# Four-bit weights read in their stored layout and turned on TensorE, single f32 products outside the FFN, and an order list for each engine

### Which function is being tuned?

```python
x = LN(x + A(x))                       # x is (4, 512, 256); A: softmax(x^T x) over the channels, applied to x
w = (q - 7.5) * repeat(scale, 64)      # 4-bit codes; one scale for 64 values along the input axis
y1 = x @ w_up.T + b_up + x @ up_a @ up_b            # 256 -> 1024, LoRA of rank 16
y2 = relu(y1) @ w_down.T + b_down + relu(y1) @ down_a @ down_b
x = LN(x + y2)
xs = (roll(x, -T/2) @ W_shift.T) * g + x * (1 - g)  # g = sigmoid(gate)
xn = LN(xs) * gamma + beta
k, v = xn @ W_key.T, xn @ W_value.T
wkv = exp(-u * sigmoid(k)) * v;  state = state * w + wkv   # scan over time
x = LN(x + states @ W_output.T)
x = LN(x + top-2 of 8 experts (gelu FFN, width 128) + shared gelu FFN)
```

### What was edited?

- Codes are sent as they are stored (output rows on partitions), all in one tensor of eight chunks; the scales are 64 columns of the constants and are applied along the free axis, on VectorE for all chunks (`deq`).
- The LoRA product opens the PSUM area of a chunk, and `join` adds the turned chunk to it by four f32 products with the identity. ScalarE copies the high part from PSUM, VectorE subtracts for the low part.
- `up` applies the second relu in place in PSUM, and VectorE subtracts from there; three banks instead of two take turns.
- Attention, shift and key/value products are single f32 products, each turn of theirs one copy on one engine. The FFN and the experts keep split products.
- The norm's epsilon goes into the statistics instead of a step of its own.
- Expert weights have a stage of their own; both parts are fetched once the eight joins are done.
- PLAN becomes one list for each engine; several steps have another place.

```diff
+FOLDS = (("up", 0), ("up", 1), ("dn", 0), ("up", 2), ("dn", 1), ("up", 3), ("dn", 2), ("dn", 3))
-PLAN = """ ... """                  # one list for all engines
+PLAN = {
+    "pe": """
+    warm.0.6 lora.0 lora.1 energy.0 energy.1 energy.2 energy.3 xT.0 xT.1 join.0 xT.2 xT.3 lora.2 lora.3 PT.0 PT.1 join.1 attn.0 attn.1
+    join.2 attn.2 attn.3 join.3 x1T.0 x1T.1
+    up.0 up.1 up.2 up.3 down.0 lora.4 join.4 up.4 down.1 lora.5 join.5 up.5 down.2 up.6 down.3 lora.6 join.6 up.7 down.4 x1T.2 x1T.3
+    lora.7 join.7 down.5 up.8 up.9 down.6 down.7 up.10 up.11 centre down.8 up.12 y2T.0 y2T.1 down.9 up.13 shift.1 shift.0 down.10 up.14
+    down.11 y3T.1 y3T.0 up.15 down.12 kv.0 rbc.0 down.13 down_last.0 down_last.1
+    y2T.2 y2T.3 warm.1.2 shift.3 shift.2 y3T.3 y3T.2 warm.2.4 kv.1 rbc.1 warm.2.4 resid.4.0 resid.4.1 warm.2.6
+    outp.0 outp.1 warm.2.7 x3T.0 x3T.1 warm.2.3 logits.0 eup_high.0 logits.1 eup.0 eup.1
...
+    "act": """
+    softmax.0 softmax.1 xT.0 soft_scale.0 soft_scale.1 xT.2 hi.0 PT.0 hi.1 hi.2 hi.3 x1T.0 x1T.1 up.0 up.1 gate_consts up.2 up.3
+    hi.4 up.4 hi.5 up.5 up.6 hi.6 up.7 x1T.2 x1T.3 hi.7 up.8 up.9 b2_high up.10 up.11 moe.0.0 y2T.0 up.12 moe.0.1 up.13 keep_scale.0
+    moe.1.0 up.14 y3T.1 y3T.0 up.15 moe.1.1 kv_copy.0 kv_tanh.0 kv_exp.0 gate_hi moe.2.0
+    y2T.2 y2T.3 keep_scale.2 y3T.3 y3T.2 moe.2.1 kv_copy.1 kv_tanh.1 kv_exp.1 gelu_table moe.3.0 moe.3.1 moe.4.0 moe.4.1
+    x3T.0 x3T.1 eup.0 eup.1 gating eparts.0 eparts.1 eup.2 eup.3 gT eup.4 eparts.2 eup.5 eparts.3 eup.6 eparts.4 eup.7 eparts.5 eup.8
...
+    "dve": """
+    deq.0 softmax.0 softmax.1 deq.1 soft_recip.0 soft_recip.1 xT.1 soft_scale.0 soft_scale.1 xT.3 lo.0 PT.1 lo.1 deq.2
+    ln_sum.1.0 ln_sum.1.1 ln_aggr.1.0 ln_aggr.1.1 deq.3 ln_apply.1.0 ln_apply.1.1 lo.2 x1T.0 x1T.1 lo.3
+    ln_sum.1.2 ln_sum.1.3 ln_aggr.1.2 ln_aggr.1.3 deq.4 up.0 deq.5 up.1 ln_apply.1.2 ln_apply.1.3 up.2 lo.4 up.3 deq.6 up.4 lo.5 deq.7 up.5
...
+    "pool": """
+    consts ln_rstd.1.0 ln_rstd.1.1 with_bias.0 with_bias.1 gate_consts l1_fold with_bias.2 with_bias.3 moe.0.0 moe.0.1 ln_rstd.2.0 moe.1.0
+    ln_rstd.3.0 moe.1.1 gate_lo ln_rstd.2.1 moe.2.0 ln_rstd.3.1 moe.2.1 b2_split moe.3.0 moe.3.1 moe.4.0 moe.4.1 ln_rstd.4.0
+    ln_rstd.5.0 ln_rstd.5.1
...
 @block.sync
-            sp.dma_start(wq[:, :, 0:512].bitcast(I32), d_upq[:, :, 0:512]).then_inc(ld_upq[0], 16)
-            load_scales(sp, 0, 1)       # and the other codes and scales
+            for i in range(4):
+                at = slice(2 * i * FOLD, 2 * (i + 1) * FOLD)
+                sp.dma_start(stage[:, at].bitcast(I32), d_q[:, at]).then_inc(ld_q[i], 16)
...
-            for n in range(8):
-                sp.wait_ge(deq_done[n], 1)
+            sp.wait_ge(join_ps, 8)
             sp.dma_start(mup.rearrange("p u t h -> p (u t h)"), d_mup).then_inc(ld_mup, 16)
-
-            sp.wait_ge(fold_lo, 8)
             sp.dma_start(mdn.rearrange("p u d -> p (u d)"), d_mdn).then_inc(ld_mdn, 16)
 @block.gpsimd
-            def deq(n): ...             # chunks 1 and 3
-            def fold_low(n): ...
-                at = slice(h, h + 1) if n >= 4 else slice(2 * h, 2 * h + 2)
-                g.tensor_tensor(rstd[n][:, at], veps[n][:, at], mhalf[:, 0:at.stop - at.start], ALU.pow).then_inc(ln_r[n], 1)
+                at = slice(h, h + 1) if n == 5 else slice(2 * h, 2 * h + 2)
+                g.tensor_tensor(rstd[n][:, at], mv[n][:, at, 1], mhalf[:, 0:at.stop - at.start], ALU.pow).then_inc(ln_r[n], 1)
 @block.scalar
             act.dma_start(cols[:], d_cols).then_inc(ld_cols, 16)
+            act.dma_start(lora, d_lora).then_inc(ld_lora, 16)
             a.preload_act_table(ACT.Exp)
...
-                a.activation(rbuf[r][:], Ub[n % 2][:, 0:HALF], ACT.Relu, bias=bias).then_inc(hid_r, 1)
-                a.activation(r_hi[r][:], Ub[n % 2][:, 0:HALF], ACT.Relu, bias=bias).then_inc(hid_hi, 1)
+                a.activation(r_hi[r][:], u_bank(n), ACT.Relu, bias=bias).then_inc(hid_hi, 1)
+                a.activation(u_bank(n), u_bank(n), ACT.Relu, bias=bias).then_inc(hid_r, 1)
 @block.vector
             def deq(n):
+                dve.wait_ge(ld_cols, 16)
+                dve.wait_ge(ld_q[n // 2], 16)
+                w = stage[:, n * FOLD:(n + 1) * FOLD].rearrange("p (a b) -> p a b", b=BLOCK)
+                scale = cols[:, C_SCALE + 8 * n:C_SCALE + 8 * n + 8].rearrange("p (a b) -> p a b", b=1)
+                v.scalar_tensor_tensor(out=w, in0=w.bitcast(I32), scalar=-7.5, in1=scale.to_broadcast((P, 8, BLOCK)),
+                                       op0=ALU.add, op1=ALU.mult).then_inc(deq_done, 1)
+            def fold_low(n):
+                dve.wait_ge(fold_hi, n + 1)
+                v.tensor_tensor(fold_into(n, 1), fold_area(n), f32(fold_into(n, 0)), ALU.subtract).then_inc(fold_lo, 1)
...
 @block.tensor
             def lora_step(n):
+                kind, c = FOLDS[n]
                 pe.wait_ge(ld_lora, 16)
...
+                for i in range(2):
...
+                    mm(fold_area(n)[:, i, :], a, b, start=i == 0, stop=False, skip_group_check=True)
+            def join(n):
...
+                pe.wait_ge(deq_done, n + 1)
+                for i in range(2):
+                    for j in range(2):
+                        op = mm(fold_area(n)[:, j, i * P:(i + 1) * P], folded(n)[:, i, j * P:(j + 1) * P], ident,
+                                start=False, stop=i == 1 and j == 1, skip_group_check=True)
+                op.then_inc(join_ps, 1)
             def attn(s):
...
-                    op = three(presum(1, s), xT_hl, PT_hl, (slice(None), j, tok(s)), (slice(None), j, slice(None)),
-                               j == 0 and s != 3, j == DT - 1)
+                    op = mm(presum(1, s), xT[:, j, tok(s)], PT[:, j, :], start=j == 0, stop=j == DT - 1, skip_group_check=True)
...
 host
+    q = np.stack([(up_q if kind == "up" else dn_q)[:, c] for kind, c in FOLDS], axis=1).reshape(P, 8 * FOLD)
+    scales = np.stack([(up_s if kind == "up" else dn_s)[:, c] for kind, c in FOLDS], axis=1).reshape(P, 64)
+    cols[:, C_SCALE:C_SCALE + 64] = scales
```

More of the change, by code:

```diff
@@ L43 @@
 C_B1 = C_BUP + HT
-N_COLS = C_B1 + NU
+C_SCALE = C_B1 + NU
+N_COLS = C_SCALE + 64
+FOLD = 512
 L_UPA, L_UPB, L_DNA, L_DNB, N_LORA = 0, D, D + H, D + 2 * H, 2 * D + 2 * H
 W_SH, W_KV, W_WO, W_GW, N_L1 = 0, DT * D, DT * D + DT * P, DT * D + DT * P + D, DT * D + DT * P + D + DT * E
[L52 to L73, removed]
@@ new lines, in steps, with nth @@
+def steps(text):
+    words = (word.split(".") for word in text.split())
+    return [(name, *map(int, args)) for name, *args in words]
+ORDER = {engine: steps(text) for engine, text in PLAN.items()}
+TURNS = ("xT", "PT", "x1T", "y2T", "y3T", "x3T")
+BANK_TURNS = [[s for s in ORDER["pe"] if s[0] in TURNS and s[0] != "PT" and s[1] % 2 == i] for i in range(2)]
+def nth(engine, step, same=0, names=None):
+    names = names or step[:1]
+    kin = [s for s in ORDER[engine] if s[0] in names and s[1:1 + same] == step[1:1 + same]]
+    return kin.index(step) + 1
@@ L94, in build_program, with run @@
+def run(engine, ops):
+    for name, *args in ORDER[engine]:
+        ops[name](*args)
+FOLDS = (("up", 0), ("up", 1), ("dn", 0), ("up", 2), ("dn", 1), ("up", 3), ("dn", 2), ("dn", 3))
 def build_program():
@@ L125, in f32 @@
             return ap.bitcast(F32)
[L127 to L131, removed]
+        Tb, Ub, Db, Mb = [[ctx.enter_context(nc.psum_tensor(n + str(i), [P, 512], F32)) for i in range(2)] for n in "TUDM"]
+        ring_banks = Ub + Mb[:1]
+        fold_banks = Ub + Db + [Tb[0], Db[1], Tb[1], Db[1]]
         gbc_banks = Tb + [Mb[1], Mb[0]]
@@ L140, in build_program @@
         ex_k = x[:].rearrange("p s d -> p (s d)")[:, T:2 * T]
-        xT_hl = pair("xT", [P, DT, T])
+        xT = sb("xT", [P, DT, T])
         nmx, esum, erec = sb("nmx", [P, DT]), sb("esum", [P, DT]), sb("erec", [P, DT])
@@ L145, in build_program @@
         wkv = prob[:].rearrange("p t d -> p (t d)")
[L146 to L155, removed]
+        PT = sb("PT", [P, DT, D])
+        stage = sb("stage", [P, 2 * NU * D])
+        mup = stage[:, 0:NU * D].rearrange("p (u t h) -> p u t h", u=NU, t=DT)
+        mdn = stage[:, NU * D:2 * NU * D].rearrange("p (u d) -> p u d", u=NU)
         mup_hl, mdn_hl = pair("mup", [P, NU, DT, P]), pair("mdn", [P, NU, D])
@@ L178, in build_program @@
         kvr = l1[:, W_KV:W_WO].rearrange("p (t s) -> p t s", t=DT)
-        sh_hl = pair("shift_w", [P, DT, D])
+        gw = l1[:, W_GW:N_L1].rearrange("p (t e) -> p t e", t=DT)
         kvg = sb("kvg", [P, DT, P])
-        kv_hl = pair("kv_w", [P, DT, P])
         gw_parts = sb("gate_w", [P, DT, 2 * E], F32R)
@@ L189, in build_program @@
         mean_w = sb("mean_w", [P, P])
-        y3T_hl = x1T_hl
+        y3T = sb("y3T", [P, DT, T])
         states = sb("states", [P, T])
         x3 = sb("x3", [P, 2, D])
-        x3T_hl = PT_hl
+        x3T_hl = [part[:, :, 0:HALF] for part in x1T_hl]
         b2 = sb("b2", [GR, D])
@@ L206, in build_program @@
```

(111 more changed lines are left out.)

333 lines of the change are left out of this document (124 added, 209 removed).

### What does the profiler show before the change?

How to read it: one execution, slowest core, us unless ns; L and a number is a source line. 1 busy time by engine, 2 the same in 40 slices (tenths; PEclk the granted TensorE clock), 3 DMA queues, 4 the chain that set the end, 5 groups by cost and what they waited for, 6 DMA issues and landing times.

```text
span 110.1 us, 2141 instructions; the slowest of 8 cores (106.5 to 110.1 us)
## 1 busy us (share of the span) xinstructions
PE 83.6 (76%) x532; PEld 69.3 (63%) x532; DVE 69.9 (63%) x174; ACT 49.5 (45%) x116; POOL 47.9 (43%) x55
## 2 busy tenths in 40 slices
PE   4549663850599979996889949867958899999930
PEld 1048413610488969985889938764722699899920
DVE  4000327605859999799758999899557554457462
ACT  4000306400257954797099746446750255466200
POOL 6200077470749932599049962876923000000030
PEclk9999999999558999999999999999999999999997
DMA  0989999999700000949100000000000000000002
GB/s 6 229 140 170 202 217 237 214 251 241 178 21 0 9 0 15 368 129 379 69 0 0 3 0 6 0 0 3 0 0 0 9 0 0 0 0 6 0 0 95
DMA packets 3106, 8.80 MB, mean 80 GB/s; under 512 B 365, under 2 KB 775, under 8 KB 2823
## 3 DMA queue, kind: packets, MB, share of 16 engines
q1 hardware_dynamic: 2775, 8.16, 28.8%
q10 hardware_dynamic: 320, 0.51, 2.4%
HBM read 8.41 MB, written 0.26 MB: 79 GB/s over the span
## 4 chain that ended last, share of the span: by engine, by line
PE 32%; DMA 21%; DVE 17%; issue 11%; SPq 8%; ACT 6%; POOL 2%; DVEq 1%; ACTq 0%; POOLq 0%
DMA stage_s<-d_dn_scale 14%; PE D L822 9%; PE U L1056 7%; DMA stage_q<-d_moe_dn 7%; SPq L301 4%; PE U L822 3%; PE T L844 3%; PE D L881 3%; DVE stats L630 2%; SPq L317 2%; ACT r_hi L488 2%; DVE stage_q L611 2%; DVE late L660 2%; PE M L881 2%; DVE late L669 2%
## 5 line engine op out<-in xcount | busy, mean ns | idle before, releaser
L406 POOL TENSOR_TENSOR rstd<-veps,mhalf 128x2 f32<-128x2 f32 (+1 forms) x10 | 6.8, 686 | 36.1 <-DVE veps L641 36.1
L611 DVE SCALAR_TENSOR_TENSOR stage_q<-stage_q,stage_s 128x512 f32<-128x512 int32 x6 | 6.6, 1100 | 8.1 <-DMA stage_s<-d_dn_scale 4.9
L694 DVE TENSOR_TENSOR r_lo<-r,r_hi 128x256 fp32r<-128x256 f32 x16 | 9.7, 621 | 1.4 <-ACT r_hi L488 1.4
L822 PE MATMUL U<-x1T_hi,up_w_hi 128*128 128x256 f32 x32 | 9.9, 309 | 0.4 <-ACT r_hi L488 0.4
L822 PE MATMUL D<-dn_w_hi,r_hi 128*128 128x256 f32 x32 | 9.4, 292 | 0.8 <-DVE r_lo L694 0.8
L822 PE MATMUL U<-x1T_lo,up_w_hi 128*128 128x256 f32 x32 | 9.2, 286 | 0.0
L822 PE MATMUL U<-x1T_hi,up_w_lo 128*128 128x256 f32 x32 | 9.1, 285 | 0.0
L487 ACT ACTIVATE r<-U,cols 128x256 f32<-128x256 f32 x16 | 7.6, 475 | 3.2 <-PE U L822 3.1
L822 PE MATMUL D<-dn_w_lo,r_hi 128*128 128x256 f32 x32 | 9.0, 282 | 0.0
L822 PE MATMUL D<-dn_w_hi,r_lo 128*128 128x256 f32 x32 | 9.0, 282 | 0.0
L844 PE MATMUL T<-cols,x 128*128 128x128 f32 x28 | 5.5, 302 | 3.9 <-DVE x L676 2.8
(11 more groups left out here) (189 smaller groups left out, 271.0 us busy)
## 6 DMA issues: line engine op xcount, KB each, us to landing
stage_s<-d_moe_up SPq DMA_DIRECT2D x1, 1280.0 KB, 5.6
stage_q<-d_moe_dn SPq DMA_DIRECT2D x1, 1280.0 KB, 7.5
stage_q<-d_up_q SPq DMA_DIRECT2D x2, 512.0 KB, 13.4
stage_q<-d_dn_q SPq DMA_DIRECT2D x2, 512.0 KB, 16.0
stage_s<-d_dn_scale SPq DMA_DIRECT2D x4, 256.0 KB, 14.7
stage_s<-d_up_scale SPq DMA_DIRECT2D x3, 256.0 KB, 13.8
l<-d_l SPq DMA_DIRECT2D x1, 520.0 KB, 17.9
x<-d_x SPq DMA_DIRECT2D x2, 256.0 KB, 5.9
```

What stands on the lines that cost most here:

```text
L406: g.tensor_tensor(rstd[n][:, at], veps[n][:, at], mhalf[:, 0:at.stop - at.start], ALU.pow).then_inc(ln_r[n], 1)
L611: v.scalar_tensor_tensor(out=w[fold_at(n)], in0=w[fold_at(n)].bitcast(I32), scalar=-7.5, in1=s[fold_at(n)], op0=ALU.add, op1=ALU.mult).the ...
L694: v.tensor_tensor(r_lo[r][:], rbuf[r][:], f32(r_hi[r][:]), ALU.subtract).then_inc(hid_lo, 1)
L822: op = mm(dst, w_hl[w][cols_at], m_hl[m][rows_at], start=first and i == 0, stop=last and i == 2, skip_group_check=True)
```

### What were the times without the change?

| | |
|---|---|
| time, median of 3 (range) | 113.1 us (113.05 to 113.23) |
| span of the profiled execution, slowest of 8 cores | 110.1 us (cores 106.5 to 110.1) |
| TensorE / VectorE / ScalarE / GpSimd busy | 83.6 / 69.9 / 49.5 / 47.9 us |
| transfers | 8.80 MB, of which codes 2.0 MB and scale broadcasts 2.0 MB (8 of 256 KB) |
| first product of the FFN (`up.0`) | 32.9 us |
| last product of the FFN | 69.3 us |
| turns for the experts | from 86.25 us |
| last product of the experts | 104.9 us |

### Faster or slower?

Slower: a run takes 15.5% more time than it did.

The changed kernel takes 131.1 us (median; 130.06 to 136.54) where the kernel before takes 113.1 us: 1.155 times as long, interval 1.148 to 1.162. The ratio is taken over the runs in which no die ran slower than the other at a lower clock, and so is not quite that of the medians. The forecast was 107.3 us, range 104.8 to 110.6.

A forecast was written before the change was run, and what follows sets the result against it. Compute, no longer transfers, was to end the front; TensorE was busy 32.1 of the FFN's 36.4 us. Sum: 113.1 - 8 (front) + 2.5 (FFN) - 0.5 (stage behind) - 0.2 (expert tail), near 107; predicted 107.3 us, range 104.8 to 110.6.

The forecast's parts named there:

- The first up product at 25 us, 8 us earlier: Load and attention front: over 10 us of scale transfers fall away, compute ends it, first FFN product 8 us earlier.
- its way to the other side: First product waits for LoRA data ahead of energy (4 us), joins stall behind VectorE in FFN (5 us): 115 us; slower 0.06.
- The FFN 2 to 3 us longer: FFN stage: joins and earlier kv.0 and rbc.0 add 4.7 us, attention half leaves (1.8 us), idle time partly filled.
- The term for the joins: FFN on TensorE: each join, four f32 products of 128 columns, adds about 0.86 us.
- the order lists: FFN stage: order lists and shorter copies fill perhaps half of the 4.3 us of idleness.
- The stage behind the FFN 0.5 us shorter: Between FFN and experts, 17.0 us: some 2 us saved, most given back by the last four expert splits.
- the saving of some 2 us: Stage between FFN and experts: one copy per turn, no epsilon step and constants made earlier save some 2 us.
- The experts unchanged: Expert stage: its length stays as it was, its tail saves 0.2 us.
- Single f32 products save no TensorE time: Outside the FFN: single pair 0.86 us against six split products 0.85 us; gains VectorE and ScalarE steps, not TensorE time.

### Why was the prediction wrong?

The main cause of the 18 us is that TensorE waits for steps that stand in the wrong place on the new lists or share a buffer, and that its clock falls behind such waits. With these waits taken away and all the arithmetic of the change kept, the kernel took 112.9 us in place of 131.1, about as long as the kernel before (113.1 us; measured once more beside it, the kernel before had 110.8 and 111.1 us as its shortest times). The change does not pay even then: by the spans of the slowest cores, the front is 3.5 us shorter and the stage behind the FFN 1.5 us, but the FFN is 6.2 us longer and the experts 0.5 us.

**The first up product at 25 us, 8 us earlier.** This step failed first. The transfers did shrink, from 8.80 to 6.74 MB, and with them the wait for the scales. But the first product came at 33.2 us, because nothing was summed for TensorE: between 9.3 and 31.7 us it is busy 21.9 of 22.4 us with LoRA, energy, turns, four joins and attention. And it begins late, as its list puts LoRA ahead of energy and the LoRA data land at 9.2 us; with energy first, TensorE could begin at 7.5 us. With LoRA behind energy alone the first product came at 28.1 us and the kernel took 125.5 us. With every wait taken away it came at 29.4 us on the slowest core and at 25.2 us on the quickest. The forecast named this wait as its way to the other side (4 us); the 5.1 us measured at that product include 1.8 us by which the first LoRA instructions behind the gap ran slower (3.75 for 1.92 us). Added to the forecast, the 4 and 5 us of that way make 116 us and not the 115 it gives, still 15 us short.

**The FFN 2 to 3 us longer.** It became 13.3 us longer. Two parts of that failed. With the waits gone the stage is still 6.2 us longer than before, as TensorE has 39.0 us of work there and had 32.1 us. The term for the joins was near: 1.1 us each in sequence for the 0.86 us that the sum had. But the sum has no term for LoRA products that moved: the kernel before makes seven of eight ahead of the FFN, five of them while it waits for transfers, and the eighth, of 0.86 us, behind its first FFN product; the changed kernel makes four in the FFN, 1.05 us each, 3.3 us more. And the order lists were to fill half of the 4.3 us of idle time; with the waits gone 3.5 us are left, of which TensorE spends 1.2 us behind two joins, until ScalarE (0.6 us) and VectorE (0.7 us) have copied the new weights one after the other.

The other 7 us, 5.3 us of idle time and 1.9 us of products at a lower clock, are two waits ahead of one shift product (shift.0) that the sum left out. One is the fetch of the expert weights: it is issued at 54.1 us, after the last join, where the kernel before issued its two fetches at 42.7 and 47.5 us; ScalarE's list has a split (the making of the high and low part of an expert weight) ahead of an FFN step, up.14, and GpSimd's list has one ahead of the reciprocal standard deviation (rstd) of norm 2. The other is that this shift product must wait until VectorE has read the one before it, as both use one PSUM bank. Taking away the fetch alone brought some 1 us by the ratio (1.144 for 1.155), within the noise, since the second chain still held TensorE for 2.3 us on every core; a PSUM area of its own for the shift product together with the rstd ahead of the split then brought 3.7 us more (124.6 for 128.3 us).

**The stage behind the FFN 0.5 us shorter.** It became 1.3 us longer. The stage takes 15.5 for 17.0 us once no split is in the way, so that the saving of some 2 us that was said for copies, epsilon and constants was near, though no run takes these apart. That the last splits follow the table load and precede the norm's rstd was seen, and priced at about 1.5 us; it cost about 3 us, from 96.6 us, when the statistics were ready, to 99.7 us.

**The experts unchanged.** Their instructions are, but the four splits leave TensorE idle for 3.9 us until 101.2 us, and between 102.0 and 110.5 us it then runs at a mean granted clock of 0.61: the stage took 22.3 for 18.7 us. With the splits placed earlier it took 19.2 us at the full clock, and the kernel 125.5 us. So the same misplaced steps cost as much again in clock as in waiting.

On all eight cores of the changed kernel the granted clock was at 1.2 GHz behind that gap of 3.9 us; with every wait taken away, where TensorE stands still for at most 1.0 us at a time in the 10 us ahead of the experts, it did not fall before their end on any core. The Trainium skill, page "TensorE: Matmul & The Clock Gate", section "Part 1: The HAM clock gate (the "warmup" mystery)", says that "the default state is throttled, and activity releases the throttle". By that rule, the trace agrees there. But a long gap is not the only way to the lower clock: with three quarters of each join left out, core 2 ran at a granted clock of 0.51 from 44.5 to 51.4 us, behind a gap of 1.0 us that cost no clock where the joins were whole. What made the difference is not shown.

**Single f32 products save no TensorE time.** They save none, and they cost a little: a pair over 256 columns takes 0.86 us, where six split products take 0.72 us in a row. The 0.85 us that the forecast took for the six is one group right behind a LoRA product, so that its price of the pair was right and that of the six too high. VectorE's busy time fell from 69.9 to 55.9 us and GpSimd's from 47.9 to 29.2 us; no run shows what that alone is worth. TensorE's rose from 83.6 to 100.4 us.

What stays open is the exact price of the joins. With three quarters of their products left out the FFN took 40.4 to 40.8 us on four cores, 2 us less than with whole joins, and 43.5 us at a clock of 0.92 on the other four, 1 us more, and the time of the kernel did not change (113.2 for 112.9 us).

### What carries over to other kernels?

When a wait for data is taken away, sum the work of each engine up to the same point before saying what ends the stage: here TensorE had 22 us of it. The work that an engine did during that wait has to be counted where it goes: here three LoRA products moved into the FFN, where TensorE had little idle time. When one order becomes a list for each engine, look in every list at what stands directly ahead of each short step of the critical chain (an rstd, a relu): a step of 1.3 us that nobody needs yet delays it by its length and by its own wait, and a gap of TensorE can be paid twice, by itself and by the clock behind it. A wait that the chain names can hide another; only its removal shows that, and a look at the other cores (here four of eight already showed the second wait alone).
